# Context attention with transposed fp32 scores, the second tile's values inside the first layer, and a new order of the layers' steps

### Which function is being tuned?

```python
xn = layernorm(x)                                   # (1, 1024, 128)
kp, vp, qp = ctx @ Wk.T, ctx @ Wv.T + bv, xn @ Wq.T + bq
probs = softmax(qp @ kp.T / sqrt(128))              # 1024 x 6404
x = x + (probs @ vp) @ Wo.T + bo
y = layernorm(x)
for l in range(2):
    q, k, v = split(shift_token(y) @ wqkv[l])       # 8 heads of 64
    q, k = rotary_xpos(l2norm(q) * q_scale[l], l2norm(k) * k_scale[l])
    y = y + local_attention(q, k, v) @ wo[l]        # windows of 64, one window back
    h = layernorm(shift_token(y)) * ln_g[l] + ln_b[l]
    a, g = split(h @ w1[l] + b1[l])
    y = y + (a * gelu(g)) @ w2[l] + b2[l]
out = x + y
```

### What was edited?

Context attention now works on one query tile at a time. A context tile is the stationary side and the queries the moving one, so scores come out keys by queries, in one plain fp32 matmul per context tile. ScalarE moves them to SBUF in groups of four tiles. VectorE takes the maximum over the tiles per query and lane, TensorE turns it, VectorE reduces it over the lanes, and TensorE spreads it over all partitions. VectorE and GpSimd subtract it, ScalarE does the exp, and the result is the stationary side of the value matmul, with no turning. A column of ones beside the values gives the sum of the probabilities. Tile 1's value matmuls, with their last subtractions and exps, are now steps in the table that orders the layers, beside tile 0's layer 0. The table is new: of steps that are ready, those of tile 1 stand ahead of those of tile 0. The fillers are placed anew. The weights of the layers have SBUF of their own and are loaded behind the context without a wait. The first tile of x, the query matrix and its bias are loaded first. The diff, cut to its core:

```diff
--- before.py
+++ after.py
...
+    past0=(0.00, 39.31, 0.00, 77.04),
+    past1=(0.00, 41.15, 0.00, 78.87),
+    table_e=(0.00, 53.04, 0.00, 95.29),
+    table_g=(0.00, 40.68, 0.00, 78.39),
+    turn_y=(8.50, 21.69, 54.66, 55.30),
...
+TAIL_AT = dict(
+    take=(3.10, 16.18),
+    turn_x=(4.14, 16.78),
+    copy_x=(4.47, 17.11),
+    proj_x=(5.23, 17.50),
+    add_x=(5.66, 18.36),
+    pow_x=(6.94, 20.23),
+    norm_x=(7.65, 21.37))
+GROUP_AT = dict(
+    weigh_x={0: 0.00, 1: 1.09, 2: 2.18, 3: 3.27, 4: 4.36, 5: 5.45, 6: 6.54, 7: 7.63, 8: 8.72, 9: 10.45, 10: 12.18, 11: 13.91, 12: 15.00},
+    sub_x={9: 0.50, 10: 1.15, 11: 1.80, 12: 2.45},
+    exp_x={8: 1.20, 9: 1.78, 10: 2.36, 11: 2.94, 12: 3.52})
+N_GROUPS = 13
+LATE_SUB, LATE_EXP = min(GROUP_AT["sub_x"]), min(GROUP_AT["exp_x"])
+WHEN = {(step, *unit): at for step in STEP_AT for unit, at in zip(UNITS, STEP_AT[step])}
+WHEN.update({(step, 0, t): at for step in TAIL_AT for t, at in enumerate(TAIL_AT[step])})
+WHEN.update({(step, g, 1): at for step in GROUP_AT for g, at in GROUP_AT[step].items()})
+ORDER = sorted(WHEN, key=WHEN.get)
+QUERY1_AFTER = 2
+BUSY_FIRST = [6, 4, 1, 3]
+BUSY_AT = {('turn_q', 0, 0): 2,
...
-    PARTS = 2
-    tiles_of = [12, KT - 12]
-    keys_of_part = [tiles_of[0] * P, tiles_of[1] * P + TAIL]
...
+    G = 4
+    NG = -(-(KT + 1) // G)
+    NBANK = 4
+
+    def tiles_of(g):
+        return range(g * G, min(KT, (g + 1) * G))
+
+    def has_tail(g):
+        return g == NG - 1
+
+    assert NG == N_GROUPS and KT - (NG - 1) * G + 1 <= G
+    PIECE_GROUPS = [1, 1, 2, 2, 2, 2, 3]
...
+    MAX_OF = [(0, 4), (4, 8), (8, 12), (12, 13)]
+    MAX_AFTER = {last - 1: i for i, (first, last) in enumerate(MAX_OF)}
+
+
+    SUB0_DVE = [4, 7, 10]
+    SUB0_POOL = [g for g in range(NG) if g not in SUB0_DVE]
+    EXP0_AFTER = {6: 0, 8: 1, 9: 2, 11: 3, 12: 4}
+    SUB1_EARLY, EXP1_EARLY = LATE_SUB, LATE_EXP
...
-            keyT = a("keyT", [P, 2, NKEYS], F32R)
-            qh = a("qh", [P, 2, NT * P], F32R)
-            qT = a("qT", [P, NT * P])
-            w4 = a("w4", [P, 4, D])
-            S = a("S", [P, 2 * NKEYS])
-            vals = a("vals", [P, 2, KT + 1, D], F32R)
-            turned = a("turned", [P, RING, G, 2, 2 * P], F32R)
...
+            keyT = sb("keyT", [P, NKEYS], F32, first)
+            S0 = sb("S0", [P, KT + 1, P], F32, first)
+        S = [S0, S1]
...
-            sp.dma_start(x_sb[:, :, :], x_tok).then_inc(ld_x, 16)
-            sp.dma_start(w4[:, 1, :], Wk).then_inc(ld_w, 16)
-            sp.dma_start(bqc[:, :], bq.rearrange("(p a) -> p a", a=1)).then_inc(ld_w, 16)
-            for i in range(NPIECE):
-                sp.dma_start(rawT[:, key_piece(i)], ctx_keys[:, key_piece(i)]).then_inc(ld_k[i], 16)
...
+            sp.dma_start(x_sb[:, 0, :], x_tok[:, 0, :]).then_inc(ld_x[0], 16)
+            sp.dma_start(w4[:, 1, :], Wk).then_inc(ld_wk, 16)
+            for i in range(2):
+                sp.dma_start(keyT[:, key_piece(i)], ctx_keys[:, key_piece(i)]).then_inc(ld_k[i], 16)
...
-            sp.wait_ge(scores_ready, N_SCORES)
-            sp.dma_start(wqkv_sb[:, :, :], wqkv.rearrange("l p n -> p l n")).then_inc(ld_qkv, 16)
...
-            def three(o, lh, ll, rh, rl):
-
-                pe.matmul(o, lh, rh, start=True, stop=False)
-                pe.matmul(o, lh, rl, start=False, stop=False)
-                return pe.matmul(o, ll, rh, start=False, stop=True)
...
+            def scores(j, g):
+
+                k = j * NG + g
+                pe.wait_ge(ld_k[piece_of(g)], 16)
+                if k >= NBANK:
+                    pe.wait_ge(scores_moved, k - NBANK + 1)
+                b = psum[:, k % NBANK, :]
+                for i, t in enumerate(tiles_of(g)):
+                    m = pe.matmul(b[:, i * P:(i + 1) * P], keyT[:, t * P:(t + 1) * P], qT[:, j, :], start=True, stop=True)
+                if has_tail(g):
+                    i = KT - g * G
+                    m = pe.matmul(b[0:TAIL, i * P:(i + 1) * P], keyT[:, KT * P:NKEYS], qT[:, j, :], start=True, stop=True)
+                m.then_inc(scores_ready, 1)
+
+            def turn_top(j):
+
+                pe.wait_ge(top_ready, j + 1)
+                for i in range(len(MAX_OF)):
+                    m = pe.transpose(psum[:, 4, i * P:(i + 1) * P], top[:, j, i, :], ident)
+                m.then_inc(top_turned, 1)
+
+            def spread(j):
+
+                pe.wait_ge(nm_ready, j + 1)
+                pe.matmul(psum[:, 5, 0:P], nm[:, j:j + 1].broadcast_to([P, P]), ident, start=True, stop=True)\
+                    .then_inc(nm_spread, 1)
+
+            def weigh(j, g):
+
+                pe.wait_ge(exp_ready[j], g + 1)
+                o = psum[:, 6 + j, 0:D + 1]
+                for t in tiles_of(g):
+                    pe.wait_ge(ld_c[t // load], 16)
+                    m = pe.matmul(o, S[j][:, t, :], vals[:, t, 0:D + 1], start=t == 0, stop=False)
+                if has_tail(g):
+                    pe.wait_ge(ld_t, 16)
+                    m = pe.matmul(o, S[j][0:TAIL, KT, :], vals[0:TAIL, KT, 0:D + 1], start=False, stop=True)
+                return m
...
-            def turn(u, g):
-                last_tile = group(u, g)[-1]
-                c = min((last_tile[0] + last_tile[1] - 1) // (2 * CW[u]), NCH[u] - 1)
-                pe.wait_ge(prob_ready, max(exp_at[u, 0, c], exp_at[u, 1, c]) + 1)
-                b = enter(("T", u, g))
-                for s, (c0, rows, _) in enumerate(group(u, g)):
-                    for j in range(2):
-                        m = pe.transpose(b[0:rows, s * 256 + j * P:s * 256 + (j + 1) * P],
-                                         Sh[u][:, j, c0:c0 + rows], ident)
-                m.then_inc(ring_ready, 1)
-
-            def weigh(u, g):
-
-                pe.wait_ge(ring_done, at["T", u, g] + 1)
-                if u and g == 0:
-                    pe.wait_ge(pre_act, 3)
-                    pe.wait_ge(bias_made, 1)
-                slot = group_at[u, g] % RING
-                for s, (c0, rows, t) in enumerate(group(u, g)):
-                    if t < piece:
-                        pe.wait_ge(vl_first, 1)
-                    else:
-                        pe.wait_ge(vl_ready, t // piece)
-                    start, stop = g == 0 and s == 0, g == NG[u] - 1 and s == len(group(u, g)) - 1
-                    for i, (v, w) in enumerate(((0, 0), (0, 1), (1, 0))):
-                        m = pe.matmul(psum[:, 6 + u, 0:NT * P], vals[0:rows, v, t, :], turned[0:rows, slot, s, w, :],
-                                      start=start and i == 0, stop=stop and i == 2)
-                m.then_inc(pv_done, 1)
...
+            query(0)
+            pe.wait_ge(q_moved, 1)
+            for g in range(NG):
+                scores(0, g)
+                if g == QUERY1_AFTER:
+                    query(1)
+            pe.wait_ge(q_moved, 2)
+            for g in range(NG):
+                scores(1, g)
+                if g == 1:
+                    pe.wait_ge(ld_wvo, 32)
+                    pe.wait_ge(x_moved, 1)
+                    pe.transpose(psum[:, 6, 0:D], w4[:, 3, :], ident).then_inc(pre_pe, 1)
+                if g == 2:
+                    turn_top(0)
+                if g == 4:
+                    spread(0)
+                if g == 7:
+                    pe.wait_ge(bvr_ready, 1)
+                    pe.wait_ge(pre_act, 2)
+                    pe.matmul(psum[:, 6, D:2 * D], w4[:, 2, :], woT, start=True, stop=True)
+                    pe.matmul(psum[:, 6, 2 * D:3 * D], bvr[:, :], woT, start=True, stop=True).then_inc(pre_pe, 1)
+            pe.wait_ge(pre_act, 3)
+            pe.wait_ge(bias_made, 1)
+            pe.wait_ge(ones_set, 1)
+            for g in range(NG):
+                m = weigh(0, g)
+                if g == 2:
+                    turn_top(1)
+                if g == 4:
+                    pe.wait_ge(negm_ready, 1)
+                    spread(1)
+            m.then_inc(ctx_made, 1)
+
+            def weigh_x(g, _):
+                m = weigh(1, g)
+                if has_tail(g):
+                    m.then_inc(ctx_made, 1)
+
+            def turn_x(_, t):
+                pe.wait_ge(ctx_taken, t + 1)
+                if t == 0:
+                    pe.wait_ge(scores_moved, 2 * NG)
+                pe.transpose(bank(t, 0)[:, 0:P], osb[:, t, 0:D], ident).then_inc(u_turned, 1)
+
+            def proj_x(_, t):
+                pe.wait_ge(u_moved, t + 1)
+                pe.matmul(bank(t, 1)[:, 0:D], uT[:, t, :], wvo[:, :], start=True, stop=True).then_inc(out_made, 1)
...
+            act.dma_start(bqc[:, :], bq.rearrange("(p a) -> p a", a=1)).then_inc(ld_bq, 16)
+            act.dma_start(w4[:, 0, :], Wq).then_inc(ld_wq, 16)
             act.dma_start(ident, mats[:, 0, :]).then_inc(ld_m, 16)
+
+            def move_scores(j, g):
+
+                k = j * NG + g
+                act.wait_ge(scores_ready, k + 1)
+                b = psum[:, k % NBANK, :]
+                n = len(tiles_of(g))
```

(230 more changed lines are left out.)

623 lines of the change are left out of this document (150 added, 473 removed).

### Where does the old version spend its time?

How to read it: one execution, slowest core, us unless ns; L and a number is a source line. 1 busy time by engine, 2 the same in 40 slices (tenths; PEclk the granted TensorE clock), 3 DMA queues, 4 the chain that set the end, 5 groups by cost and what they waited for, 6 DMA issues and landing times.

```text
span 161.3 us, 2838 instructions; the slowest of 8 cores (156.3 to 161.3 us)
## 1 busy us (share of the span) xinstructions
PE 142.4 (88%) x998; PEld 121.6 (75%) x998; DVE 99.8 (62%) x248; ACT 88.9 (55%) x211; POOL 52.4 (32%) x53
## 2 busy tenths in 40 slices
PE   2199890999998999999997989999999988999993
PEld 2188790988997999988485778898677566888883
DVE  1229944999828856847699852513559985324642
ACT  3058728668089897501722997630182749952062
POOL 0101991979210075004596400100148433000200
PEclk9999998589999999999999999956999999999999
DMA  4799799200086982000000000000000000000000
GB/s 87 172 300 328 160 301 377 82 2 0 0 215 254 230 250 44 12 0 0 4 0 0 2 0 4 0 0 0 4 2 0 0 0 4 0 0 0 6 0 20
DMA packets 9237, 11.54 MB, mean 72 GB/s; under 512 B 3640, under 2 KB 6792, under 8 KB 9224
## 3 DMA queue, kind: packets, MB, share of 16 engines
q1 hardware_dynamic: 8936, 11.24, 23.2%
q10 hardware_dynamic: 288, 0.13, 0.3%
HBM read 11.29 MB, written 0.08 MB: 70 GB/s over the span
## 4 chain that ended last, share of the span: by engine, by line
PE 50%; DVE 13%; ACT 11%; issue 8%; DMA 8%; SPq 6%; POOL 1%; POOLq 0%; DVEq 0%; ACTq 0%
PE psum L576 10%; DMA S<-in_ctx_dram 8%; PE psum L506 6%; ACT prob L936 5%; PE psum L649 4%; PE psum L558 4%; PE psum L737 4%; PE psum L792 4%; SPq L447 4%; DVE S L1117 4%; PE psum L764 2%; PE psum L803 2%; PE psum L712 2%; PE psum L754 2%; PE psum L743 2%
## 5 line engine op out<-in xcount | busy, mean ns | idle before, releaser
L506 PE MATMUL psum<-mat 128*128 128x128 f32 x206 | 30.4, 293 | 3.2 <-DMA mat<-in_mats_dram 3.2
L506 PEld LDWEIGHTS psum<-mat 128*128 128x128 f32 x206 | 27.2, 203 | 6.4 <-DMA mat<-in_mats_dram 3.2
L1132 DVE TENSOR_TENSOR turned<-psum,turned 128x512 fp32r<-128x512 f32 x25 | 16.8, 687 | 11.6 <-ACT turned L862 11.4
L576 PE MATMUL psum<-turned,vals 128*128 128x256 f32 (+1 forms) x153 | 23.3, 293 | 0.1
L862 ACT CAST turned<-psum 128x512 fp32r<-128x512 f32 x25 | 14.3, 587 | 10.6 <-PE psum L558 10.6
L576 PEld LDWEIGHTS psum<-turned,vals 128*128 128x128 f32 (+1 forms) x153 | 19.6, 190 | 0.5 <-DVE turned L1132 0.3
L499 PE MATMUL psum<-keyT,qh 128*128 128x406 f32 (+2 forms) x32 | 12.8, 400 | 4.6 <-DVE S L1117 4.6
L1051 POOL TENSOR_TENSOR rinv<-ss,minus_half 128x8 f32<-128x8 f32 x8 | 13.8, 1734 | 6.2 <-DVE ss L1263 6.1
L836 ACT ACTIVATE S<-S,nmax 128x812 f32<-128x812 f32 (+2 forms) x16 | 15.5, 970 | 0.6 <-DVE nmax L1123 0.6
L1117 DVE TENSOR_SCALAR_CACHE_REDUCE S<-psum 128x812 f32<-128x812 f32 (+2 forms) x16 | 15.5, 984 | 0.4 <-PE psum L501 0.2
L558 PE MATMUL psum<-mat,S 128*128 128x128 f32 (+1 forms) x102 | 15.4, 279 | 0.0
(11 more groups left out here) (147 smaller groups left out, 259.9 us busy)
## 6 DMA issues: line engine op xcount, KB each, us to landing
S<-in_ctx_dram SPq DMA_DIRECT2D x5, 640.0 KB, 15.3
S<-in_ctx_keys_dram SPq DMA_DIRECT2D x5, 406.0 KB, 9.4
wqkv_sb<-in_L_ffn_wqkv_dram SPq DMA_DIRECT2D x1, 1536.0 KB, 8.8
S<-in_ctx_keys_dram SPq DMA_DIRECT2D x2, 384.0 KB, 7.8
w_sb<-in_L_ffn_w_dram SPq DMA_DIRECT2D x1, 682.0 KB
rotl<-in_rot_tab_dram SPq DMA_DIRECT2D x2, 256.0 KB, 8.5
wo_sb<-in_L_ffn_wo_dram SPq DMA_DIRECT2D x1, 512.0 KB, 10.5
S<-in_ctx_keys_dram SPq DMA_DIRECT2D x1, 404.0 KB, 10.0
```

Source lines behind the costliest of these rows:

```text
L506: pe.matmul(into[:, 0:P], ident, ident, start=True, stop=True)
L576: m = pe.matmul(psum[:, 6 + u, 0:NT * P], vals[0:rows, v, t, :], turned[0:rows, slot, s, w, :], start=start and i == 0, stop=stop and i == 2)
L1132: dve.tensor_tensor(turned[:, k % RING, 0:w, 1, :], psum[:, ring_bank[i], 0:256 * w].rearrange("p (a b) -> p a b", b=256), turned[:, k % R ...
```

### How fast was the old version?

| | us |
|---|---|
| median of 3 runs (range) | 162.77 (162.75 to 165.65) |
| span of the profiled execution, slowest core (all cores) | 161.3 (156.3 to 161.3) |
| busy in the span: TensorE, VectorE, ScalarE, GpSimd | 142.4, 99.8, 88.9, 52.4 |
| 11.0 to 27.0 us: TensorE busy, VectorE busy, granted clock | 12.7, 11.0, 0.99 |
| 27.0 to 43.5 us: the same | 15.2, 16.3, 0.80 |
| 43.5 to 75.7 us: the same | 31.1, 21.2, 1.00 |
| 75.7 to 113.0 us: the same | 35.8, 22.2, 0.91 |
| 113.0 to 161.3 us: the same | 43.2, 27.5, 1.00 |

### What happened to the run time?

Run time went up by 10.2%.

The change made the kernel slower: 178.61 us median (177.94 to 179.77) against 162.77 us, ratio 1.102 with a 95% interval of 1.083 to 1.122. I had forecast 148.5 us. The profiled execution spans 176.6 us on its slowest core, core 1. In some executions the cores of one die show a lower clock (near 0.8) and longer spans than the others; ratios, and times called undisturbed, leave these out.

A forecast was written before the change was run, and what follows sets the result against it. TensorE was to bound the context part, other engines just fitting: 47 us to the end of tile 0's values, 6 us to its first layer, 86 us of layers, 8 us for tile 1's values: 147 us span, 148.5 us time, range 143 to 156.

The forecast's parts named there:

- One fp32 matmul costs 0.22 us: Context attention: a plain fp32 matmul costs two records, 0.22 us; 51 for scores and 51 for values per tile, 11.2 us each.
- Scores start at 11 us, and two score stages and tile 0's values end at 47 us, since the other engines just fit: Context part: 34 us of TensorE stages plus 2 us of waits, with ScalarE, VectorE and GpSimd fitting beside 11 us stages.
- Tile 0 needs 6 us to reach its first layer: Between tile 0's context values and its first layer: about 6 us, where the equivalent before was 4 us.
- The layers take their 86 us, and the values among them cost 8 us: Both layers: 86 us, plus 8 us charged for tile 1's 11 us of value matmuls, which partly replace fillers.
- The strongest way to be slower: Context part: TensorE gaps lower its clock, fp32 matmuls double, layer 0 stretches 12 us, 167 us; slower by over 2%: 0.07.

### Why was the prediction wrong?

The main cause of the loss is layer 1, not the context. With layer 1 alone put back to the old order and its fillers, the kernel took 166.8 us (ratio 1.019) instead of 178.6 us (1.102). With only the new context attention, the layers as they were, it took 164.1 to 165.2 us, as fast as before (ratio 1.004). With that kernel's layer 1 put into the new order and its fillers, an undisturbed execution took 177.0 us.

What makes the new layer 1 slow is mostly TensorE's clock. Its order has both tiles' scores waiting in PSUM while ScalarE works on tile 1's exps; the bank that the fillers write holds unread scores of tile 0 then, so no filler stands in the exps' gaps. TensorE waited there 0.5 and 0.9 us, and from about 141 us on the profiled core its granted clock was 0.50 (1.2 GHz) for 20 us, while it was mostly what the end waited for. Every core had 17 to 27 us of half clock in layer 1. These runs bear on it:

- The old order of layer 1 without its 43 fillers took 176.0 us, with them 166.8 us; the clock on core 3 between 138 and 160 us was 0.68 and 0.92.
- The new order with 17 more fillers in those gaps took 172.5 us in its one undisturbed execution, instead of 178.6 us; on the four cores where the half clock went, the spans were 167.1 to 168.7 us, where the same cores had 173.2 to 175.0 us, and 162.8 to 164.6 us with the old layer 1. So in the profiled executions of these cores the half clock was worth 5 to 8 of the 10 to 12 us.
- With a quarter of the maxima everything came 10 us sooner, and the half clock stayed.

The exps' gaps are not the only place where the clock falls. On one core of the new kernel it fell at 134 us, on two cores with the 17 more fillers at 133 and 135 us, each time ahead of these gaps and some 2 us behind another gap of 0.9 us.

The Trainium skill, TensorE: Matmul & The Clock Gate, Part 1, says that the chip sets TensorE's clock to 1.2 or 2.4 GHz by how busy TensorE has been of late; the runs with fillers taken out and put in agree.

A second part is a stop behind ScalarE. An early load of Gelu's table stood between tile 1's and tile 0's exps, so Gelu's table was loaded and then Exp's again (1.28 us each load), and two fillers ahead of tile 1's value matmuls waited for tile 0's exps. With the load moved and these two fillers left out the kernel took 175.6 us, 3.0 us less, at the same half clock. The costs overlap, so they need not add up.

The forecast of 147 us of span was 53 us to tile 0's first layer and 94 us from there. On core 3 the first part took 70.4 us and the second 104.6 us. Step by step, what the prediction said:

- **One fp32 matmul costs 0.22 us.** Nearly right: 24 records took 2.75 us, 0.23 us for each pair, and at a granted clock of 0.90 a run of 72 took 8.84 us, 0.25 us for each pair.
- **Scores start at 11 us, and two score stages and tile 0's values end at 47 us, since the other engines just fit.** This is the first step that failed. On the profiled core scores began at 13.9 us and ended at 42.7 us, the values began at 46.5 us and ended near 62 us, 15 us late. I took a maximum over 2,048 elements from a contiguous reduction of 512 (0.68 us, so 2.7 us). Over a tile's stored scores, read 128 elements apart, it took 3.7 us; with the ends 11.6 us a tile, not 9. In VectorE's order the bias stood behind the second tile's second maximum, and the value matmuls waited 3.8 us for it; VectorE could subtract the second tile's maximum only from 55 us on. With a quarter of the maxima both tiles entered the layers 10.4 us sooner on one core, and the kernel took 169.9 us. So the context part gained nothing over the old one: with it alone, the tiles entered the layers at 76.3 and 76.8 us, before at 73.8 and 74.7 us.
- **Tile 0 needs 6 us to reach its first layer.** About 8 us: it entered at 70.5 us on the profiled core.
- **The layers take their 86 us, and the values among them cost 8 us.** Failed, and this is where the kernel became slower than before rather than no faster. From tile 0's entry at 70.4 us to the end it took 104.6 us on core 3, not 94 us. With only layer 1 put back it took 95.8 us there (68.8 to 164.6 us), so the 86 us and the charge of 8 us for the values held to 2 us, and what failed is that the new order of layer 1 would keep the old durations. Layer 0 was no problem for tile 1, which left it at 120.1 us against 119.1 us before; but tile 0, its steps behind tile 1's, left it at 119.5 us instead of 109.1 us, and layer 1 took 55.5 us from there instead of 48.2 us. I read the durations of the layers from the old trace and did not ask which fillers the new order still allowed, though the diff turns the condition on the fillers into an assertion and has none in the exps of layer 1.
- **The strongest way to be slower: gaps in the context part lower the clock, tile 0's values end near 60 us, layer 0 stretches by 12 us, 167 us.** The values did end near 62 us. But the granted clock over the context was 0.86 to 0.93 on that core; it was at half only from about 47 to 51 us, behind the wait for the bias, and the long half clock came in layer 1. The mechanism was there, mostly in the wrong stage, and given a chance of 0.07.

Open: why the half clock lasts some 20 us once it has come, though TensorE is busy 17.6 of 20 us in it; what starts it on the cores where it comes ahead of the exps' gaps; and how the loss would share out between clock and stop if both were mended in the new order; that was not tried. That a stagger of the tiles by hand in both layers lost 8 us more (186.6 us) was seen and not taken apart.

### What carries over to other kernels?

A new order of steps carries its fillers with it: before costing a reordering by the old durations, look where TensorE will wait, whether a filler has a PSUM bank there that is free (the 17 added ones wrote 96 lanes of the occupied bank that hold no scores), and what a filler's own wait stops. Price an engine that is "off the path" by the same shape and access pattern, and by the order of its queue: one bias addition behind two maxima held up 51 matmuls. When a change replaces several things, run them apart: here the new context attention cost nothing and gained nothing, and a new table of times for one layer, with its fillers, lost 12 us.

### What did the runs show of the hardware?

- The clock fell though TensorE was busy 18.1 of the 20 us ahead of it (120 to 140 us on core 3) and had no gap over 1 us from 138 to 142 us. With 17 fillers in gaps of 0.5 to 2.6 us it stayed at 1.00 on four of the eight cores.
- A reduction of 512 contiguous elements took 0.68 us. Read 128 elements apart, 512 took 1.05 us and 2,048 took 3.7 us, whether GpSimd was working or not.
- A VectorE subtraction of 512 elements from SBUF took 1.7 us while GpSimd did the same, and 0.59 us afterwards (13 in 7.65 us):

```profile
35.38 3.40 DVE L1093 TENSOR_TENSOR S<-S,negm 128x512 f32<-128x512 f32 x2
...
52.73 7.65 DVE L1093 TENSOR_TENSOR S<-S,negm 128x512 f32<-128x512 f32 x13 [1.62 <-ACT negm L817]
```

  These rows are of core 4 of the new kernel; GpSimd's ten subtractions there took 13.4 us, 1.34 us each, and ended at 46.1 us. The Trainium skill, SBUF — State Buffer, section "SBUF: two separate sides", says that VectorE with two SBUF inputs and GpSimd hold one port pair by turns, each for a whole instruction. The trace agrees: the subtractions, with two inputs, slow down, the reductions, with one, do not.
